# Second router: squared deviations summed on ScalarE, capacity test once per row

## The edit

For the third and fourth router pass (`SQUARED`, 64 blocks) VectorE no longer takes block statistics. The router's weights get a ninth column of -1/128, so the logits' matmul also yields minus the mean of each token; ScalarE then squares each block with that as bias and sums along the channels. The matmul has 128 columns as before. In the routing call the buffer's start is added to the ranks and the capacity test is made once, on the row of 8 experts, in place of once per choice.

```diff
+MEAN = E8
+SQUARED = (2, 3)
...
+            link(g.memset(gate_s[:, MEAN:2 * E8], 0.0))
+            g.memset(gate_s[:, MEAN:MEAN + 1], -1.0 / C)
...
-                    m = t.matmul(zp[u][:, E8 * k:E8 * k + P], tnc4[u][:, k, :],
-                                 gate_s.rearrange("p (a e) -> p a e", a=1).to_broadcast([P, P // E8, E8]), start=True, stop=True)
+                    m = t.matmul(zp[u][:, 2 * E8 * k:2 * E8 * k + P], tnc4[u][:, k, :],
+                                 gate_s.rearrange("p (a e) -> p a e", a=1).to_broadcast([P, P // E8 // 2, 2 * E8]),
+                                 start=True, stop=True)
...
+            def squares(n):
+
+                if n * KB // TURN4 not in SQUARED:
+                    return
+                act.wait_ge(sem("lg4_raw"), n + 1)
+                done = squared[0]
+                squared[0] += 1
+                if done >= 2:
+                    act.wait_ge(sem("squared"), done - 1)
+                for blk in range(KB * n, KB * n + KB):
+                    last = A(square[n % 2][:, blk % KB, :], xt[:, blk, :], ACT.Square, bias=lg2[:, blk, MEAN:MEAN + 1],
+                             accum_out=square_sum[:, blk:blk + 1])
+                last.then_inc(sem("squared"), 1)
+
             def router(turn, last=False):
                 chunk_out(2 * turn + 1, 1)
                 logits_out(2 * turn, 0)
                 if not last:
                     chunk_out(2 * turn + 2, 0)
+                squares(2 * turn)
                 logits_out(2 * turn + 1, 1)
+                squares(2 * turn + 1)
...
-            repeat(act, 0, EARLY, router)
+            for turn in range(EARLY):
+                router(turn)
             weights(GROUPS)
...
-                    o.link(v.tensor_tensor(place, place, per_e(carry), ALU.add))
-                    o.link(v.tensor_tensor(carry, carry, total, ALU.add))
+                    o.link(v.tensor_tensor(taken, carry, cap_base, ALU.add))
+                    o.step(v.tensor_tensor(carry, carry, total, ALU.add))
+                    o.link(v.tensor_tensor(place, place, per_e(taken), ALU.add))
+                    o.link(v.tensor_tensor(work, place, per_e(cap_end), ALU.is_ge))
+                    o.link(v.scalar_tensor_tensor(out=place, in0=work, scalar=float(NOWHERE), in1=place,
+                                                  op0=ALU.mult, op1=ALU.add))
                     dve.wait_ge(sem("weighed"), r + 1)
-                    for k in range(2):
+                    for k, at in enumerate((pick, best)):
                         o.link(v.tensor_tensor(both, hots[k], place, ALU.mult))
-                        o.link(v.tensor_reduce(pick, both, AX_X, ALU.add))
-                        o.link(v.tensor_tensor(both, hots[k], per_e(cap_base), ALU.mult))
-                        o.link(v.tensor_reduce(best, both, AX_X, ALU.add))
-                        o.link(v.tensor_tensor(best, best, pick, ALU.add))
-                        o.link(v.tensor_scalar(pick, pick, float(CAP), None, ALU.is_ge))
-                        o.link(v.scalar_tensor_tensor(out=best, in0=pick, scalar=float(NOWHERE), in1=best,
-                                                      op0=ALU.mult, op1=ALU.add))
-                        o.link(v.tensor_scalar(pick, pick, -1.0, 1.0, ALU.mult, ALU.add))
-                        o.link(v.tensor_tensor(weight[:, k, half], weight[:, k, half], pick, ALU.mult))
-                        o.link(v.tensor_copy(slot[:, k, half].bitcast(I32), best))
+                        o.link(v.tensor_reduce(at, both, AX_X, ALU.add))
+                        o.step(v.scalar_tensor_tensor(out=weight[:, k, half], in0=at, scalar=float(NOWHERE),
+                                                      in1=weight[:, k, half], op0=ALU.is_lt, op1=ALU.mult))
+                        o.link(v.tensor_copy(slot[:, k, half].bitcast(I32), at))
...
-                for k in range(TURN4):
-                    last = v.bn_stats(st_r[:, k, :], xt[:, TURN4 * turn + k, :])
-                o.link(last)
-                o.step(v.memset(idle[:, 0:1], 0.0))
-                token_stats(v, o, st_r, mean_r, var_r, rst_r, 1e-5, TURN4)
+                if turn in SQUARED:
+                    dve.wait_ge(sem("squared"), TURN4 // KB * (SQUARED.index(turn) + 1))
+                    o.link(v.tensor_scalar(var_r, square_sum[:, blks], 1.0 / C, 1e-5, ALU.mult, ALU.add))
+                else:
+                    dve.wait_ge(sem("st4_ready"), turn + 1)
+                    o.step(v.memset(idle[:, 0:1], 0.0))
+                    token_stats(v, o, st_r, mean_r, var_r, rst_r, 1e-5, TURN4)
```

More of the change, by code:

```diff
@@ L136 @@
 GATHERS_AHEAD = 4
+ROUTER_LINKS = [RSQRT_LINKS + (4 if turn in SQUARED else 4 + STAT_LINKS) for turn in range(B // 4)]
 FIN_RING = 4
@@ L199, in metaformer @@
         wg_sum = arena.take(E8)
-        gate_s = arena.take(E8)
+        gate_s = arena.take(2 * E8)
         gate_sum = arena.take(E8)
         prefer = arena.take(E8)
-        cap_base = arena.take(E8)
+        cap_base, cap_end = arena.take(E8), arena.take(E8)
         carry = arena.take(E8)
@@ L316, in metaformer @@
         rst_r = arena.take(TURN4)
+        lg2 = arena.take(NBLK, MEAN + 1)
+        square_sum = arena.take(NBLK)
+        square = [arena.take(KB, P) for _ in range(2)]
         def scratch(name, *shape):
@@ L384, in _ @@
             ld(moe_wg_s, moe_wg)
-            ld(gate_s, gate_w.rearrange("e c -> c e"))
+            ld(gate_s[:, 0:E8], gate_w.rearrange("e c -> c e"))
             def aside(n):
@@ L588, in _ @@
             g.iota(cap_base, pattern=[[CAP, E8]], base=0, channel_multiplier=0, **exact)
+            g.iota(cap_end, pattern=[[CAP, E8]], base=CAP, channel_multiplier=0, **exact)
             g.iota(tile_no, pattern=[[1, max(G_PAIRS)]], base=0, channel_multiplier=0, **exact)
@@ L732, in set_up @@
                     t.matmul(zp[1][:, 0:E8], ones, moe_wg_s, start=True, stop=True)
-                    t.matmul(zp[1][:, E8:2 * E8], ones, gate_s, start=True, stop=True).then_inc(sem("wt_done"), 1)
+                    t.matmul(zp[1][:, E8:2 * E8], ones, gate_s[:, 0:E8], start=True, stop=True).then_inc(sem("wt_done"), 1)
                 for n in WEIGHT_PARTS.get(j, ()):
@@ L1296, in logits_out @@
                 act.wait_ge(sem("lg4_done"), n + 1)
-                A(logits[:, bass.ds(KB * n, KB), :], zp[u][:, 0:KB * E8].rearrange("p (k e) -> p k e", e=E8), ACT.Copy
-                  ).then_inc(sem("lg4_raw"), 1)
+                A(lg2[:, bass.ds(KB * n, KB), :], zp[u][:, 0:2 * KB * E8].rearrange("p (k e) -> p k e", e=2 * E8)[:, :, 0:MEAN + 1],
+                  ACT.Copy).then_inc(sem("lg4_raw"), 1)
+            squared = [0]
+            def squares(n):
[10 more added lines that the diff above has]
+                last.then_inc(sem("squared"), 1)
             def router(turn, last=False):
@@ L1365, in _ @@
             v = nc.vector
-            cst = Order(dve, sem("dve_const"), 0, 8)
+            cst = Order(dve, sem("dve_setup"), 0, 8)
             dve.wait_ge(sem("iotas"), 1)
@@ L1536, in aside @@
                 if n == 1:
-                    o = Order(dve, sem("dve_taps"), 0, 3)
+                    o = Order(dve, sem("dve_setup"), 0, 3, 8)
                     ti = tap_sign.bitcast(I32)
@@ L1566, in route_part @@
                 hots = [e_hot[:, k, 0:blocks] for k in range(2)]
-                lg = logits[:, half, :]
+                lg = logits[:, half, :] if r < GROUPS else lg2[:, half, 0:E8]
                 def first_of(value, src, hot):
@@ L1822, in _, with block_stats @@
             dve.wait_ge(sem("x3_ready"), C // 4)
+            def block_stats(turn):
+                for k in range(TURN4):
+                    last = v.bn_stats(st_r[:, k, :], xt[:, TURN4 * turn + k, :])
+                last.then_inc(sem("st4_ready"), 1)
             def router(turn):
-                o = Order(dve, sem("dve_router"), turn, 5 + STAT_LINKS + RSQRT_LINKS)
+                o = Order(dve, sem("dve_router"), 0, ROUTER_LINKS[turn], sum(ROUTER_LINKS[:turn]))
                 blks = slice(TURN4 * turn, TURN4 * turn + TURN4)
                 wide = lambda z: z.to_broadcast([P, TURN4, E8])
-                for k in range(TURN4):
-                    last = v.bn_stats(st_r[:, k, :], xt[:, TURN4 * turn + k, :])
-                o.link(last)
-                o.step(v.memset(idle[:, 0:1], 0.0))
-                token_stats(v, o, st_r, mean_r, var_r, rst_r, 1e-5, TURN4)
+                if turn in SQUARED:
[5 more added lines that the diff above has]
+                    token_stats(v, o, st_r, mean_r, var_r, rst_r, 1e-5, TURN4)
                 last = rsqrt(v, o, var_r, rsi_r.bitcast(I32), rst_r,
@@ L1837, in router @@
                 o.link(last)
-                v.scalar_tensor_tensor(out=rows[:, blks, SHIFT], in0=mean_r, scalar=-1.0, in1=rows[:, blks, RSTD],
-                                       op0=ALU.mult, op1=ALU.mult).then_inc(sem("norm4_ready"), 1)
+                if turn in SQUARED:
```

(13 more changed lines are left out.)

## The computation

```python
def _ln_t(v, eps=1e-05):
    m = jnp.mean(v, axis=-1, keepdims=True)
    s = jnp.var(v, axis=-1, keepdims=True)
    return (v - m) / jnp.sqrt(s + eps)

def _L1_ffn_ref(x, gate_w, w1, b1, w2, b2):
    C = math.ceil(CAP_FACTOR * N / E)                 # 2560
    xf = x.reshape(N, Dx)
    probs = jax.nn.softmax(xf @ gate_w.T, axis=-1)
    topk_vals, topk_idx = jax.lax.top_k(probs, K)     # K = 2
    topk_vals = topk_vals / topk_vals.sum(-1, keepdims=True)
    flat_e = topk_idx.reshape(N * K)
    onehot = jax.nn.one_hot(flat_e, E, dtype=jnp.int32)
    pos = jnp.cumsum(onehot, axis=0)[jnp.arange(N * K), flat_e] - 1
    keep = pos < C
    ...
    w = (topk_vals.reshape(N * K) * keep).astype(x.dtype)
    out = (gathered * w[:, None]).reshape(N, K, Dx).sum(axis=1)

t = t + _L1_ffn_ref(_ln_t(t), ...)
```

## The kernel as it stood

| | us |
|---|---|
| runs, median (lowest to highest of 3) | 2027.75 (2021.53 to 2030.13) |
| profiled execution, time / span | 2027.71 / 2026.0 |

### One profiled run, no edit

How to read it: one execution, slowest core, us unless ns; L and a number is a source line. 1 busy time by engine, 2 the same in 40 slices (tenths; PEclk the granted TensorE clock), 3 DMA queues, 4 the chain that set the end, 5 groups by cost and what they waited for, 6 DMA issues and landing times.

```text
span 2026.0 us, 35885 instructions
## 1 busy us (share of the span) xinstructions
PE 1696.1 (84%) x10285; PEld 1464.5 (72%) x10285; DVE 1186.8 (59%) x4520; ACT 783.2 (39%) x1711; POOL 897.2 (44%) x939
## 2 busy tenths in 40 slices
PE   6898898889999998999999964885497887777744
PEld 5787787778888987999998854885395555555532
DVE  4377578767667444777768866569893211111158
ACT  4323333233344443555555532012394333333312
POOL 3000001673377777777754450000005777777720
PEclk8999999899999999999999986998698989999965
DMA  4267545853788865767656645652101222222168
GB/s 148 63 118 116 107 87 116 166 116 95 175 199 197 212 183 151 215 206 214 206 180 184 187 134 127 129 140 87 44 2 41 64 65 66 65 63 65 53 226 287
DMA packets 263910, 268.42 MB, mean 132 GB/s; under 512 B 69460, under 2 KB 232079, under 8 KB 262588
## 3 DMA queue, kind: packets, MB, share of 16 engines
q1 hardware_dynamic: 201532, 198.41, 38.7%
q0 software_dynamic: 28416, 55.89, 9.1%
q10 hardware_dynamic: 33792, 12.06, 2.2%
HBM read 167.37 MB, written 89.67 MB: 127 GB/s over the span
## 4 chain that ended last, share of the span: by engine, by line
PE 50%; DVE 16%; POOL 15%; issue 10%; DMA 4%; ACT 2%; DVEq 2%; SPq 1%; POOLq 0%; ACTq 0%
PE zp L758 10%; POOL results L714 6%; POOL arena L700 6%; PE tp L900 6%; PE tp L910 4%; PE gp L1079 4%; PE gp L922 3%; PE zp L922 3%; PE tp L838 2%; PE zp L910 2%; DVE arena L1710 1%; PE zp L762 1%; PE gp L854 1%; DVE arena L1916 1%; PE zp L1050 1%
## 5 line engine op out<-in xcount | busy, mean ns | idle before, releaser
L636 POOL DMA_INDIRECT slots<-arena x256 | 255.1, 996 | 461.8 <-issue 437.3
L668 POOL DMA_INDIRECT results<-arena x304 | 304.3, 1001 | 161.8 <-DVE arena L1695 82.1
L700 POOL DMA_INDIRECT arena<-table,arena x160 | 153.3, 958 | 350.1 <-DVE arena L1872 301.6
L758 PE MATMUL zp<-arena 128*128 128x256 f32 x1024 | 236.2, 384 | 10.3 <-ACT arena L1134 10.0
L900 PE MATMUL tp<-arena 128*128 128x256 f32 x912 | 222.1, 380 | 0.7 <-issue 0.7
L758 PEld LDWEIGHTS zp<-arena 128*128 128x128 f32 x1024 | 193.6, 192 | 37.4 <-ACT arena L1134 11.7
L1221 ACT ACTIVATE arena<-tp 128x512 f32<-128x512 f32 x152 | 90.9, 598 | 268.6 <-PE tp L900 266.3
L1710 DVE SCALAR_TENSOR_TENSOR arena<-tp,arena 128x256 f32<-128x256 f32 x304 | 134.7, 481 | 99.3 <-PE tp L910 70.7
L1334 ACT ACTIVATE arena<-tp,arena 128x512 f32<-128x512 f32 x160 | 109.9, 687 | 179.1 <-PE tp L1063 179.0
L714 POOL DMA_INDIRECT results<-arena x160 | 156.7, 980 | 49.8 <-issue 48.1
L1897 DVE TENSOR_TENSOR arena<-zp,arena 128x512 f32<-128x512 f32 x40 | 27.7, 692 | 252.6 <-PE zp L1050 252.6
(11 more groups left out here) (289 smaller groups left out, 3160.4 us busy)
## 6 DMA issues: line engine op xcount, KB each, us to landing
arena<-in_L_ffn_W SPq DMA_DIRECT2D x304, 192.0 KB
arena<-results SPq DMA_DIRECT2D x56, 512.0 KB, 5.0
arena<-slots SPq DMA_DIRECT2D x152, 134.0 KB
arena<-taps SPq DMA_DIRECT2D x64, 224.0 KB, 4.6
table<-arena SPq DMA_DIRECT2D x4, 2144.0 KB
arena<-in_x SPq DMA_DIRECT2D x8, 1024.0 KB, 10.7
arena<-arena SPq DMA_DIRECT2D x128, 64.0 KB
arena<-in_x SPq DMA_DIRECT2D x16, 512.0 KB
```

What stands on the lines that cost most here:

```text
L636: g.indirect_dma_start(slots[r], bass.IndirectOffsetOnAxis(ap=slot[:, k, blk:blk + 1].bitcast(U32), axis=0), rows[:, blk, :], None, bounds ...
L668: g.indirect_dma_start(results, bass.IndirectOffsetOnAxis(ap=row_at[:, q:q + 1].bitcast(U32), axis=0), y_tiles[:, q, :], None, bounds_chec ...
L700: g.indirect_dma_start(quad_in[m][:, q, :], None, table, bass.IndirectOffsetOnAxis(ap=token_at[:, tile:tile + 1].bitcast(U32), axis=0)).th ...
L758: t.matmul(dst, wg[:, j, k, :], xs[c][:, :, k, 0:P], start=(k == 0), stop=False)
```

## Expected

VectorE was taken to bound the stretch until ScalarE's squarings became the longer row. Of 21 us removed, about 5.7 us from the move and 3.2 us from the second routing call remain: 9 us, giving 2018.5 us, between 2009 and 2028 us.

## Timing with the edit

Change in run time: -0.69%.

The kernel after takes 2012.08 us (median of 10 runs, 2008.71 to 2018.9) against 2027.11 us before (10 runs, 2021.53 to 2031.01): ratio 0.9931, 95% interval 0.9916 to 0.9946. The medians differ by 15.0 us; the ratio, estimated over all the runs, stands for about 14 us, or 0.7%. The interval leaves out a change of under 0.5%. The profiled execution took 2013.78 us, its span is 2012.0 us.

A forecast was written before the change was run, and what follows sets the result against it.

The forecast's parts named there:

- Some 21 us of work leave VectorE: VectorE, third and fourth passes and two routing calls: 14.7 us of statistics and 6.4 us of routing steps removed, together 21 us.
- The terms named for the two passes: VectorE's block statistics, 6.27 and 6.17 us, plus about 1 us of small steps with each, written as 14.7 us.
- VectorE bounds this stretch, and what is taken out moves the end: Convolution's end to one-hot matmuls: VectorE sets the time; removed work moves the end until ScalarE's row is longer.
- ScalarE becomes the longer row and releases the fourth pass: Fourth router pass: the last squarings, not VectorE, release it; it ends near 1419 us instead of 1425.
- The first routing call's saving and the later ranks hide in the wait for the last squaring: First routing call: ranks some 3 us later behind squarings, hidden in the same wait; only the second call's 3.2 us count.
- 0.42 us for a squaring, so the last one ends near 1415 us and the gain is 9 us: ScalarE: 64 squarings with reads, 27 us, ending near 1415 us; 5.7 us from the move plus 3.2 us remain.
- The way to a slower kernel: ScalarE: a squaring with its read takes 0.6 us or more, ending near 1427 us; about 2031 us; slower, chance 0.04.
- Everything behind the first one-hot row keeps its length: One-hot stage to the end: the forecast lets VectorE's saving move both and names no change of length there.
- The likeliest outcome was within 0.5%, at 2018.5 us: Whole kernel: 2018.5 us expected; chances 0.51 within 0.5%, 0.45 faster by over 0.5%, 0.04 slower.

## Looking back

### Why the prediction came out as it did

The main cause: the change takes 21.7 us of work from VectorE, which sets the time between the convolution and the one-hot matmuls, and gives 9.4 us of it back as waits for ScalarE, which now has the squarings. Both sides are measured. In the traces the third and fourth router pass take 11.44 and 11.54 us before and 4.19 and 4.21 us after. The two routing calls, from the step that carries the counts on, take 10.70 and 10.71 us before and 7.14 and 7.15 us after. That is 14.58 + 7.12 = 21.7 us. The wait for the first call's ranks grew from 2.08 to 6.29 us, and a wait of 5.19 us for the last squaring is new: 4.21 + 5.19 = 9.4 us. The difference, 12.3 us, is the 12.36 us by which the stretch got shorter (100.85 to 88.49 us). With half of the squarings left out, the wait for ranks was back at 2.08 us, the wait for the last squaring was gone, and the stretch fell by a further 9.28 us; that kernel, which leaves out half of the variances of these two passes, took 2006.55 us.

- **Some 21 us of work leave VectorE.** Right: 21.7 us. The terms named for the two passes, 6.27 and 6.17 us of block statistics and about 1 us of small steps each, add to 14.4 us, not the 14.7 that was written; 14.58 was measured.
- **VectorE bounds this stretch, and what is taken out moves the end.** Right. With the new form of the routing call alone the stretch fell by 7.16 us and the kernel took 2020.66 us against 2028.53 us; the saved work went through to the end.
- **ScalarE becomes the longer row and releases the fourth pass.** Right. The fourth pass starts 61.12 us after the first block statistics, and 61.18 us with the old form of the routing call put back, where VectorE does 3.56 us more ahead of it.
- **The first routing call's saving and the later ranks hide in the wait for the last squaring.** Right. Alone, the squarings shorten the stretch by 8.76 us and the form of the call by 7.16 us; together it is 12.36 us, one call's 3.56 us less than the sum. The ranks came 4.2 us later, not 3.
- **0.42 us for a squaring, so the last one ends near 1415 us and the gain is 9 us.** Mis-sized. The squaring and its accumulator read start 0.384 us after the pair before it: over 64 of them 64 x (0.42 - 0.384) = 2.3 us less. Back-to-back evacuations also came closer, 0.9 us from one start to the next where 1.02 was reckoned. The last squaring ended at 1412.1 us, 61.1 us into the stretch where 64.2 had been forecast, so the move brought 8.8 us and not 5.7. The second routing call saved 3.56 us, not 3.2, as the two narrow steps that stay with each choice take 0.36 us together and not 0.5. The way to a slower kernel, 0.6 us for a squaring with its read, did not come.
- **Everything behind the first one-hot row keeps its length, which the sum takes for granted.** Not quite. Of the 14 us between the profiled spans, 12.36 lie in the stretch; 0.5 us lie in the one-hot matmuls (76.9 to 76.4 us) and 1.5 us in the final sums and stores, which the change doesn't touch. Why these got shorter was not tested.
- **The likeliest outcome was within 0.5%, at 2018.5 us.** That missed: the measured ratio is 0.9931 (0.9916 to 0.9946), 2012.08 us, a gain of 14 to 15 us where 9 was forecast. It lies within the range of 2009 to 2028 us. With the squarings at 0.384 us the same sum would have said 11 to 12 us.

The kernel before held the price of a squaring with its read more closely, in the evacuations of an earlier stage that also sum (ScalarE's timeline):

```profile
25.51 1.02 ACT L1168 ACTIVATE arena<-tp 128x1024 f32<-128x1024 f32 x1 [0.94 <-PE tp L808]
26.43 0.19 ACT L1168 ACTIVATION_READ_ACCUMULATOR arena<-tp 128x1 f32 x1
26.52 0.17 ACT L1121 ACTIVATE arena<-zp 128x8 f32<-128x8 f32 x1
```

The read starts 0.92 us into an instruction of 1.02 us, and the next instruction 0.09 us into a read of 0.19: both overlaps are 0.1 us. For a like instruction of 394 ns that makes 0.39 - 0.10 + 0.09 = 0.38 us from start to start, which is what was measured; the forecast's 0.42 us left about 0.04 us of overlap out.

The Trainium skill, "ScalarE: Activation LUTs", section "What ACT_TABLE_LOAD costs", puts an instruction with a pointer for its bias at about 280 ns + 0.833 ns per element, with neighbours overlapping by about 93 ns; for 128 elements that is an estimate of 387 ns. The trace agrees: 391 ns on average, and the accumulator read begins 0.29 us after the squaring does.

### What to carry to other kernels

When work moves from the engine that sets the time to one that is half idle, lay out the second engine's row from the moment its data is there to the instruction that the first one waits for, with start-to-start times; the gain is the work removed less the waits that this row creates, and it is not the sum of the parts. Look also at what queues behind the moved work on the second engine: here evacuations that feed TensorE sat behind squarings, and the ranks of the first routing call came 4.2 us later. With only the fourth pass squared, the stretch was about 2 us shorter than with both passes, though VectorE had more to do; the time of that kernel, 2014.27 us, shows no gain from it. Moved work also need not cost the same: a block's statistics took 6.27 / 32 = 0.196 us on VectorE, its squaring and read 0.384 us on ScalarE.

### What the runs showed of the hardware

The wait for an evacuation cost TensorE more than its length. The kernel after has this in TensorE's timeline: 16 logits matmuls before an idle time of 3.10 us and the same number of the same form behind it.

```profile
1381.20 1.95 PE L1024 MATMUL zp<-arena 128*128 128x128 f32 x16
...
1387.13 3.39 PE L1024 MATMUL zp<-arena 128*128 128x128 f32 x16 [3.10 <-ACT arena L1302]
1390.36 1.02 PE L880 MATMUL gp<-arena 128*128 128x512 f32 x2
1391.21 1.02 PE L881 MATMUL gp<-arena 128*128 128x512 f32 x2
```

Stretches around it in the kernel after: length, then busy time (and instructions) of TensorE's matmuls, its weight loads, VectorE, ScalarE and GpSimd, then the mean granted clock of TensorE (1.00 is 2.4 GHz, 0.50 is 1.2 GHz), the DMA share and GB/s.

```profile
1382.00:1387.00 5.00, 2.02 (x19) 1.78 (x17) 3.82 (x7) 4.97 (x24) 0.00 (x0) 0.95 0.01 3
1387.13:1390.40 3.27, 3.27 (x17) 3.27 (x18) 0.00 (x0) 3.27 (x15) 0.00 (x0) 0.57 0.00 0
1390.40:1395.60 5.20, 5.20 (x38) 4.13 (x36) 3.26 (x10) 5.15 (x23) 0.00 (x0) 1.00 0.01 2
```

In the stretch with the idle time TensorE was busy for 2.02 of 5.00 us. Behind it the granted clock was 0.57, the matmuls took 3.39 us where the 16 before took 1.95, and the ranks followed at a clock of 1.00. With the old form of the routing call put back the low clock lasted into the ranks (0.56 from 1389.5 to 1396.3 us; the four rank matmuls took 1.91 and 1.26 us a pair, not 1.02), and VectorE waited 7.73 us in place of 6.29. The Trainium skill, "TensorE: Matmul & The Clock Gate", section "What's actually happening", says that the throttled clock is the default and activity releases it; both traces agree. Of the 4.2 us by which the ranks came later, 3.39 - 1.95 = 1.4 us are the clock's, and the rest is the queue on ScalarE.

The squarings needed no table load of their own: in the kernel after the only load between 1378 and 1412 us is the one of 1.28 us for the routing call's weights, which the kernel before has too.
